# Straight-line attention graph rounded up to 128 edges per node tile: each tile of edges with its own number and its own addition, additions spread over the step

**Profile.** How to read it: one execution, slowest core, us unless ns; L and a number is a source line. 1 busy time by engine, 2 the same in 40 slices (tenths; PEclk the granted TensorE clock), 3 DMA queues, 4 the chain that set the end, 5 groups by cost and what they waited for, 6 DMA issues and landing times. The chain is left out here.

```text
span 9871.6 us, 122082 instructions
## 1 busy us (share of the span) xinstructions
PE 5659.9 (57%) x28403; PEld 4609.5 (47%) x28403; DVE 6046.3 (61%) x16360; ACT 1015.0 (10%) x3251; POOL 4758.1 (48%) x4708
## 2 busy tenths in 40 slices
PE   5868473656666666356565655534555533222997
PEld 3545252455555555245555555523333322222886
DVE  7878357466666666546666666653666655776332
ACT  0000131100000000010000000001111111111221
POOL 2323000477777777247777777721777755000000
PEclk7555697577777777567777777755555555555998
DMA  0000100344444444434444444431222288111000
GB/s 13 3 10 3 35 2 6 89 125 124 126 125 126 124 124 125 54 96 125 125 124 124 125 125 125 124 38 14 37 37 37 37 28 28 57 59 53 0 0 26
DMA packets 419462, 681.08 MB, mean 69 GB/s; under 512 B 95063, under 2 KB 292576, under 8 KB 418873
## 3 DMA queue, kind: packets, MB, share of 16 engines
q0 software_dynamic: 202656, 454.22, 23.8%
q1 hardware_dynamic: 215352, 219.74, 7.0%
q10 hardware_dynamic: 864, 0.39, 0.0%
HBM read 649.63 MB, written 24.40 MB: 68 GB/s over the span
## 5 line engine op out<-in xcount | busy, mean ns | idle before, releaser
L637 POOL DMA_INDIRECT att_kv_e<-kv,gnn_idx x3336 | 3378.3, 1013 | 2104.4 <-POOLq L85 1047.3
L786 PE MATMUL att_ps_sum<-att_vals,att_hot 128*125 128x136 f32 x6672 | 1433.4, 378 | 1780.5 <-DVE att_vals L836 1780.5
L786 PEld LDWEIGHTS att_ps_sum<-att_vals,att_hot 128*125 128x125 f32 x6672 | 1203.9, 260 | 1976.4 <-DVE att_vals L836 1976.4
L637 POOL DMA_INDIRECT max_rows<-rows,gat_idx x1128 | 1067.7, 947 | 821.9 <-POOLq L85 362.1
L812 DVE TENSOR_TENSOR att_prod<-att_ps_q,att_kv_e 128x512 f32<-128x512 f32 x834 | 576.8, 692 | 1414.2 <-DMA att_kv_e<-kv,gnn_idx 1374.1
L775 PE MATMUL att_ps_q<-qs,att_hot_t 125*128 x6672 | 1377.4, 365 | 39.8 <-DVE att_hot_t L825 29.1
L775 PEld LDWEIGHTS att_ps_q<-qs,att_hot_t 125*128 125x128 f32 x6672 | 1272.4, 277 | 96.6 <-issue 95.4
L1553 DVE CUSTOM_DVE_ANT_0 max_junk<-max_far,max_ps_b 125x256 bf16<-125x256 bf16 x2256 | 793.5, 417 | 531.4 <-PE max_ps_b L1517 530.9
L1517 PE MATMUL max_ps_b<-max_a_t,pick_head 12*125 12x256 bf16 x2256 | 553.1, 421 | 187.3 <-ACT max_a_t L1527 187.3
L797 ACT ACTIVATE att_vals<-att_clipped 128x32 f32<-128x32 f32 x834 | 191.3, 229 | 4260.2 <-DVE att_clipped L844 4260.2
L853 DVE TENSOR_TENSOR acc<-acc,att_ps_sum 125x136 f32 x1668 | 486.0, 291 | 140.1 <-DVE acc L853 26.1
(11 more groups left out here) (428 smaller groups left out, 7605.0 us busy)
## 6 DMA issues: line engine op xcount, KB each, us to landing
att_local<-gnn_loc_rows SPq DMA_DIRECT2D x834, 125.0 KB
att_kv_e<-kv,gnn_idx POOLq DMA_INDIRECT x3336, 3.2
max_local<-gat_loc_rows SPq DMA_DIRECT2D x282, 125.0 KB
gs_local<-gat_loc_rows SPq DMA_DIRECT2D x141, 250.0 KB
max_rows<-rows,gat_idx POOLq DMA_INDIRECT x1128, 3.0
kv<-proj_kv_sb SPq DMA_DIRECT2D x100, 125.0 KB
X<-in_x SPq DMA_DIRECT2D x1, 6250.0 KB
out<-X SPq DMA_DIRECT2D x1, 6250.0 KB
```

The lines of the kernel that those rows point to most:

```text
L637: pool.indirect_dma_start(rows(j, e), None, source, bass.IndirectOffsetOnAxis(ap=g.idx[:, t:t + 1], axis=0))\
L786: ins = pe.matmul(ps_sum[j % 2][0:NODE_TILE, p * 256:p * 256 + SUMS], hot[:, j, PAIR * p + e, :], vals[:, j % 2, PAIR * p + e, :], start=e ...
```

**Old kernel.**

| | before |
|---|---|
| median of 3 runs | 9875.42 us (9874.93 to 9877.83) |
| profiled execution, own time | 9873.29 us |
| profiled execution, span | 9871.6 us |
| PE busy, share of the span | 5659.9 us, 57% |
| DVE busy | 6046.3 us, 61% |
| ACT busy | 1015.0 us, 10% |
| POOL busy | 4758.1 us, 48% |

**Reference program.**

```python
def gt_layer(edge_index, embeds, qT, kT, vT, ln_s, ln_b):
    rows, cols = (edge_index[0], edge_index[1])
    n, d = embeds.shape                      # 6250, 128
    hd = d // HEAD                           # 8 heads of 16
    rowE = embeds[rows]
    colE = embeds[cols]
    q = (rowE @ qT).reshape(-1, HEAD, hd)
    k = (colE @ kT).reshape(-1, HEAD, hd)
    v = (colE @ vT).reshape(-1, HEAD, hd)
    att = jnp.clip(jnp.einsum('ehd,ehd->eh', q, k), -10.0, 10.0)
    expAtt = jnp.exp(att)
    attNorm = jax.ops.segment_sum(expAtt, rows, num_segments=n)[rows]
    att = expAtt / (attNorm + 1e-08)
    res = (att[..., None] * v).reshape(-1, d)
    agg = jax.ops.segment_sum(res, rows, num_segments=n)
    ...
```

**Patch.** The graph is told a unit of edge tiles: 1 for the attention graph (edges of a node tile are rounded up to 128), 2 for the other graph as before. The bound of the attention graph becomes 1,620 edge tiles (405 steps a layer, 417 before); that of the other graph stays. The list of node tile numbers has one entry for each edge tile (1,620 in place of 834), made by four small matmuls and two VectorE operations in place of two and one. In `attend` each edge tile's sum has its own PSUM region, VectorE makes four additions a step in place of two, and these stand between the other VectorE operations of the step, one step later than before. TensorE loads its four tile numbers before its waits rather than between its matmuls.

```diff
 class Graph:
-        self.room = RUN - 1 + PAIR * LANES - 1
-        bound = (edges + self.tiles * self.room) // (PAIR * LANES)
-        self.pairs = bound + bound % 2
-        self.edge_tiles = PAIR * self.pairs
+        self.unit = unit
+        self.room = RUN - 1 + unit * LANES - 1
+        bound = (edges + self.tiles * self.room) // (unit * LANES)
+        self.units = -(-bound // 4) * 4
+        self.edge_tiles = unit * self.units
...
 def sort_edges
-            dve.tensor_scalar(past_tile[:], s.pair_no[0:BUCKETS, 0:g.pairs], tile0_t[:, 0:1], None, ALU.is_ge)\
+            dve.tensor_scalar(past_tile[:], s.unit_no[0:BUCKETS, 0:g.units], tile0_t[:, 0:1], None, ALU.is_ge)\
...
-            owners = ps_b[0:1].rearrange("o (a x) -> o a x", a=2)[:, :, 0:g.pairs // 2]
-            dve.tensor_scalar(tiles_sb[:].rearrange("o (a x) -> o a x", a=2), owners, float(g.tiles - 1), None,
-                              ALU.min).then_inc(m["tile_ready"], 1)
+            for h, ps in enumerate(ps_rank):
+                owners = ps[0:1].rearrange("o (a x) -> o a x", a=2)[:, :, 0:g.units // 4]
+                half = tiles_sb[:, h * (g.units // 2):(h + 1) * (g.units // 2)]
+                dve.tensor_scalar(half.rearrange("o (a x) -> o a x", a=2), owners, float(g.tiles - 1), None, ALU.min)\
+                    .then_inc(m["tile_ready"], 1)
...
-            for a in range(2):
-                half = g.pairs // 2
-                ins = pe.matmul(ps_b[0:1, a * 512:a * 512 + half], s.ones16[0:BUCKETS, :],
-                                past_tile[:, a * half:(a + 1) * half], start=True, stop=True)
+            quarter = g.units // 4
+            for a in range(4):
+                ins = pe.matmul(ps_rank[a // 2][0:1, a % 2 * 512:a % 2 * 512 + quarter], s.ones16[0:BUCKETS, :],
+                                past_tile[:, a * quarter:(a + 1) * quarter], start=True, stop=True)
...
 def attend
-        ps_q, ps_sum = psum("ps_q"), psum("ps_sum")
+        ps_q, ps_sum = psum("ps_q"), psum("ps_sum", 2)
...
+        def sums_of(j, e):
+            return ps_sum[j % 2][0:NODE_TILE, e * 256:e * 256 + SUMS]
...
+            def load_tiles(k, r, j):
+                for e in range(GROUP):
+                    tiles_now[e] = node_tile(pe, k * GROUP + e)
...
-                for p in range(GROUP // PAIR):
-                    t = node_tile(pe, k * (GROUP // PAIR) + p)
-                    for e in range(PAIR * p, PAIR * (p + 1)):
-                        ins = pe.matmul(ps_q[j % 2][:, e * D:(e + 1) * D], hot_t[:, j % 2, e * LANES:(e + 1) * LANES],
-                                        at(qs, t), start=True, stop=True)
+                for e in range(GROUP):
+                    ins = pe.matmul(ps_q[j % 2][:, e * D:(e + 1) * D], hot_t[:, j % 2, e * LANES:(e + 1) * LANES],
+                                    at(qs, tiles_now[e]), start=True, stop=True)
...
-                wait(pe, m["added"], 2 * (k - 2) + 2)
-                for p in range(GROUP // PAIR):
-                    for e in range(PAIR):
-                        ins = pe.matmul(ps_sum[j % 2][0:NODE_TILE, p * 256:p * 256 + SUMS],
-                                        hot[:, j, PAIR * p + e, :], vals[:, j % 2, PAIR * p + e, :],
-                                        start=e == 0, stop=e == PAIR - 1)
+                wait(pe, m["added"], GROUP * (k - 2) + GROUP)
+                for e in range(GROUP):
+                    ins = pe.matmul(sums_of(j, e), hot[:, j, e, :], vals[:, j % 2, e, :], start=True, stop=True)
                 ins.then_inc(m["summed"], 1)
-            edge_steps(pe, total, [(-2, add_up), (1, fetch_q)])
+            edge_steps(pe, total, [(1, load_tiles), (-2, add_up), (1, fetch_q)])
...
-            def add_sums(k, r, j):
+            def add_sum(k, j, e):
+                a = at(acc, node_tile(dve, k * GROUP + e))
                 dve.wait_ge(m["summed"], k + 1)
-                for p in range(GROUP // PAIR):
-                    t = node_tile(dve, k * (GROUP // PAIR) + p)
-                    a = at(acc, t)
-                    wait(dve, m["added"], 2 * k + p)
-                    dve.tensor_tensor(a, a, ps_sum[j % 2][0:NODE_TILE, p * 256:p * 256 + SUMS], ALU.add)\
-                        .then_inc(m["added"], 1)
-            edge_steps(dve, total, [(0, dots), (2, near_hot), (0, sum_dots), (-1, weigh), (0, clip), (1, one_hot),
-                                    (-2, add_sums)])
+                wait(dve, m["added"], GROUP * k + e)
+                dve.tensor_tensor(a, a, sums_of(j, e), ALU.add).then_inc(m["added"], 1)
...
+            edge_steps(dve, total, [(0, dots), (-3, add_0), (2, near_hot), (0, sum_dots), (-3, add_1), (-1, weigh),
+                                    (-3, add_2), (0, clip), (1, one_hot), (-3, add_3)])
...
-        gnn = Graph(nc, "gnn", ins["src"], ins["dst"], 200000, NODE_TILE, 6250)
+        gnn = Graph(nc, "gnn", ins["src"], ins["dst"], 200000, NODE_TILE, 6250, 1)
-        gat = Graph(nc, "gat", ei[1], ei[0], 131072, NODE_TILE, 6250)
+        gat = Graph(nc, "gat", ei[1], ei[0], 131072, NODE_TILE, 6250, PAIR)
```

More of the change, by code:

```diff
@@ L56, with __init__ @@
 class Graph:
-    def __init__(self, nc, name, key, other, edges, parts, nodes):
+    def __init__(self, nc, name, key, other, edges, parts, nodes, unit):
         self.name, self.key, self.other = name, key, other
@@ L74, in __init__ @@
         self.loc_rows = nc.dram_tensor(f"{name}_loc_rows", [LANES * LANES * self.chunks], BF16, kind="Internal").ap()
-        self.pair_tile = nc.dram_tensor(f"{name}_pair_tile", [self.pairs], I32, kind="Internal").ap()
+        self.unit_tile = nc.dram_tensor(f"{name}_unit_tile", [self.units], I32, kind="Internal").ap()
         self.bases = nc.dram_tensor(f"{name}_bases", [self.groups, 2, BUCKETS * WIDTH], F16, kind="Internal").ap()
@@ L139, with sort_constants @@
 GROUPS = 80
-def sort_constants(nc, st, pairs):
+def sort_constants(nc, st, units):
     def sb(name, shape, dt=F32):
@@ L152, in sort_constants @@
     s.row_start = sb("row_start", [LANES, SPANS])
-    s.pair_no = sb("pair_no", [LANES, pairs], F16)
+    s.unit_no = sb("unit_no", [LANES, units], F16)
     s.rank = sb("rank", [LANES, LANES], F16)
@@ L171, in _ @@
             count(s.row_start[:], [[RUN * LANES, SPANS]], by=RUN)
-            count(s.pair_no[:], [[1, pairs]])
+            count(s.unit_no[:], [[1, units]])
             chain(pool.memset(s.zeros[:], 0.0))
@@ L229, in sort_edges @@
         past = sb("past", [BUCKETS + 1, blocks, rows], F16)
-        past_tile = sb("past_tile", [BUCKETS, g.pairs], F16)
+        past_tile = sb("past_tile", [BUCKETS, g.units], F16)
         low_dest = sb("low_dest", [LANES, blocks, SPANS])
         dest_sb = sb("dest_sb", [LANES, blocks * SPANS], I32)
-        tiles_sb = sb("tiles_sb", [1, g.pairs], I32)
+        tiles_sb = sb("tiles_sb", [1, g.units], I32)
         place_i, low_i, span_i, slot_i = (sb(x, [p, 2, BLOCK], I32) for x in ("place_i", "low_i", "span_i", "slot_i"))
@@ L268, in _ @@
                     .then_inc(base_in[k % 2], 16)
-            sp.wait_ge(m["tile_ready"], 1)
-            sp.dma_start(g.pair_tile.rearrange("(a n) -> a n", a=1), tiles_sb[:]).then_inc(m["tiles_out"], 16)
+            sp.wait_ge(m["tile_ready"], 2)
+            sp.dma_start(g.unit_tile.rearrange("(a n) -> a n", a=1), tiles_sb[:]).then_inc(m["tiles_out"], 16)
             sp.wait_ge(m["tiles_out"], 16)
@@ L322, in _ @@
             dve.tensor_scalar(rows_i[:], rows_i[:], 4, None, ALU.arith_shift_right)
-            chain(dve.tensor_scalar(tiles_i[:], tiles_i[:], 8, None, ALU.arith_shift_right))
+            chain(dve.tensor_scalar(tiles_i[:], tiles_i[:], 6 + g.unit, None, ALU.arith_shift_right))
             dve.tensor_copy(rows_f[:], rows_i[:])
@@ L336, in _ @@
             dve.tensor_copy(base16[:, 1, :], base_i[:].rearrange("m b w -> m (b w)")).then_inc(m["digits_out"], 1)
-            chain(dve.scalar_tensor_tensor(out=dest[:, 0:BUCKETS], in0=tile0[:, 0:BUCKETS], scalar=float(PAIR * LANES),
+            chain(dve.scalar_tensor_tensor(out=dest[:, 0:BUCKETS], in0=tile0[:, 0:BUCKETS], scalar=float(g.unit * LANES),
                                            in1=sums(2), op0=ALU.mult, op1=ALU.add))
@@ L448, in _ @@
                               start=True, stop=True)
-            for a in range(2):
-                half = g.pairs // 2
-                ins = pe.matmul(ps_b[0:1, a * 512:a * 512 + half], s.ones16[0:BUCKETS, :],
-                                past_tile[:, a * half:(a + 1) * half], start=True, stop=True)
+            quarter = g.units // 4
+            for a in range(4):
+                ins = pe.matmul(ps_rank[a // 2][0:1, a % 2 * 512:a % 2 * 512 + quarter], s.ones16[0:BUCKETS, :],
+                                past_tile[:, a * quarter:(a + 1) * quarter], start=True, stop=True)
             ins.then_inc(m["dests"], 1)
-            pe.wait_ge(m["tile_ready"], 1)
+            pe.wait_ge(m["tile_ready"], 2)
             def permute(k):
@@ L495, in place @@
```

(45 more changed lines are left out.)

**Forecast.** GpSimd, at 1.32 us a gather, was taken to set the pace in the attention layers, with VectorE's waiting absorbing the added additions. Sum: 9875 - 127 - 18 + 16 + 4 = 9750 us, range 9715 to 9795.

**Effect.** The edit saved 1.7% of the run time.

| | before | changed |
|---|---|---|
| median of 8 runs | 9874.38 us (9865.04 to 9880.54) | 9703.25 us (9694.13 to 9706.35) |
| profiled execution, own time | 9873.29 us | 9712.07 us |
| profiled execution, span | 9871.6 us | 9710.1 us |
| VectorE busy | 6046.3 us | 6327.6 us |
| GpSimd busy | 4758.1 us | 4636.3 us |

The changed kernel is faster: its time is 0.9826 of the one before, 95% interval 0.9815 to 0.9837, some 171 us less. That is the forecast direction, but 47 us under the forecast 9750 us and 12 us under the lower end of the range, 9715 us.

The account below looks back on a forecast made before the run.

Parts of the forecast that it names:

- The saving by count: Attention layers: 96 fewer gathers in all (1,668 to 1,620 a layer), at 1.32 us each, take off 127 us.
- The slow end of a layer: Layer ends, all-padding tiles: gathers at 1.64 us lose some 20 us per layer; rounding to 128 about halves it, 18 us off.
- Contention: Gathers beside VectorE's two more additions a step: slowed by its busy time, 32 us over 810 steps, half taken: 16 us.
- The ends: The sort's longer list of numbers and the later last additions cost some 4 us.
- Slower because the additions make the step VectorE's: Attention step: additions between other operations cost 0.7 us each, step about 5.6 us, about 9975 us; chance of slower 0.04.

**Why the direction was right and the size wrong.**

**Main cause.** Fewer gathers. The attention loop is paced by GpSimd, which issues one gather of 128 rows every 1.31 us. Rounding a node tile's edges up to 128 and not to 256 removes 96 gathers of 3,336: 96 x 1.31 = 126 us. Of these 66 were all padding and stood at the end of the layers, where taking them out saved 1.79 us each by the traces. That price is above 1.31 because all lanes of a padding gather fetch row 0: with padding pointed to different rows the kernel before took 9813.2 us in place of 9871.1, the changed one 9671.4 in place of 9703.3, and the distance between the two shrank from 171 to 142 us. So the slow row is some 29 us of the gain by the medians; the profiled executions alone put it at 14, so its size is less sure than its cause. The loop by itself, with an addition for each edge tile on the old table, took 9865.8 us beside 9871.1, which cannot be told from no change. 126, 29 and 5 make 160 us of the 171; the rest is within the spread of the runs.

**The saving by count (forecast 127 us): right.** The forecast took the pace from a stretch in the middle of a layer, where GpSimd almost never waits for a buffer, and checked that VectorE had 1.65 us of waiting a step to give. Both held: with the change VectorE's wait for rows in 600 us fell from 186 to 116 us, and GpSimd's waits for buffers stayed small, 3.7 us before and 1.2 after.

**The slow end of a layer (forecast 18 us): right in kind, too small.** The forecast said that whole tiles of padding run slower and that their stretch halves. It went from 60 gathers to 27 in a layer, and its whole price before was about 29 us a layer (pointing the padding to different rows took 58 us off both), where the forecast had counted 20: it had priced the issuing alone, and not the later landing behind the last gathers.

**Contention (forecast 16 us of loss): wrong, the step that failed.** The forecast shared the time that gathers lose by VectorE's busy time, so that two more additions a step had to slow GpSimd. VectorE's busy time did rise, from 393 to 449 us in 600 (windows of VectorE alone, the kernel before, then the changed one):

```profile
3000.00:3600.00 600.00, 393.14 (x907) 0.74 0.45 124
```

```profile
3000.00:3600.00 600.00, 448.56 (x1146) 0.74 0.46 126
```

But gathers with edges got shorter, 1.317 to 1.310 us each, a gain of 24 us: a swing of 40 us, the largest in the sum. (The forecast put the busy time at 3.9 us a step; 393 us in 113 steps is 3.5, which by its own rule makes the loss 19 us. That is not what failed.) What slows a gather is what VectorE is running when the gather begins. In the traces a gather that began during an addition or a product, which have one operand in PSUM, lost nothing (830 gathers in the kernel before, 1 us in all), and one that began during the reduction, with one operand in SBUF, nothing either. One that began in the weighing, with two operands in SBUF, lost 0.34 us on average before. The loss is what is left of that operation: in the changed kernel gathers that began in the first 0.1 us of the weighing lost 0.43 us (93 gathers), and those that began over 0.5 us into it next to nothing (213).

The spreading moved these operations against the gathers, and put an addition between the weighing and the clip. The sum of what gathers with edges took above 0.95 us each went from 200 to 174 us, which covers the 24 us. Most of the fall lies with the gathers that began in the clip, directly ahead of the comparison: 350 that lost 25 us before, 2 that lost nothing after; what the other operations gained and lost nearly cancels. Two runs back this. With the comparison's constant in PSUM, and its length and place unchanged, the gathers that began during it lost -0.3 us in place of 54.9, and the time fell to 9645.8 us, 0.9761 of the kernel before against 0.9826. With the four additions together at the end of the step VectorE was as busy as with them spread (452 and 449 us in 600), and the gathers lost 209 us in place of 174: 726 of them began in the comparison, where it had been some 170. (There VectorE set the pace, so this is not what made that kernel slower.) The weighing and the near one-hot had no run of their own; that they hold up gathers is read from the traces alone.

The evidence was in the trace of the kernel before: a gather beside an addition took 0.95 us, and one that began at 3308.92, 0.08 us into the weighing below, 1.42. It was read as a share of busy time and not by what each operation reads.

```profile
3308.84 0.68 DVE L836 TENSOR_TENSOR att_vals<-att_kv_e,att_vals 128x512 f32<-128x512 f32 x1
```

In the timeline of the changed kernel it can be seen in two lines:

```profile
3408.50 0.68 DVE L843 TENSOR_TENSOR att_vals<-att_kv_e,att_vals 128x512 f32<-128x512 f32 x1
3408.57 1.43 POOL L640 DMA_INDIRECT att_kv_e<-kv,gnn_idx  x1 [0.30 <-issue]
```

The gather begins 0.07 us into the weighing and takes 0.48 us more than 0.95; the 900 gathers that began while VectorE ran nothing took 0.95 us on average.

The Trainium skill, SBUF — State Buffer, section "Who interferes with whom", says that a VectorE instruction with two SBUF inputs contends with a GpSimd instruction that reads SBUF, and that one with at most one SBUF input, outside some faster modes, does not; the gathers, which read their row numbers from SBUF, agree with it in the weighing, the comparison, the additions, the products and the reduction. The near one-hot, with one SBUF input, cost 0.10 us a gather (436 gathers, 41.5 us before), and no run here shows why.

**The ends (forecast 4 us of loss): too small, 20 us by the profiled executions.** In the middle of a layer other operations stand between the additions; at its end nothing does, and one starts 0.83 us after another, though it takes 0.29. Ahead of each, VectorE loads the number of its node tile into a register, 0.30 us, and by the traces this load begins there only when the addition before has started. Where additions followed each other with no load between, they started 0.43 us apart in the kernel before and 0.50 us with all four together. So the larger part of the gap goes with the register load, though each addition also waits for the one before it, since two may go to the same node tile. From the start of a layer's last gather to that of its last addition it took 24.4 us in the first layer, before 15.4, and 24.3 us in the second, before 14.3. About 3 us of the 20 lie ahead of the first gather; the changed loop on the old table, whose list of numbers is hardly longer, has them too, so the longer list that the forecast named is not their cause.

**Slower because the additions make the step VectorE's (named as the strongest other way): did not come.** The forecast priced it at 0.7 us an addition, register load and waits included, with the additions spread. Spread, they left VectorE 116 us in 600 of waiting for rows. A step set by VectorE came only with all four additions at the end of the step: that kernel took 9866.1 us, 163 more than with the additions spread. VectorE waited 148 us in 600 ahead of the additions, against 22 in the changed kernel, its step became 5.45 us, and GpSimd waited for it. Of the two places tried, the finer rounding gained only with the additions spread.

With the terms as the profiled executions have them, the sum is -39.5 (gathers with edges) - 117.8 (all padding) - 24.4 (pace) + 20.2 (ends) = -161.5 us; the medians lie 171 us apart. The forecast had -145 for the first two, +16 and +4, -125 in all: it missed by 12 us in the gathers that went, by 40 in the contention, and by 16 the other way at the ends, which hid part of the miss.

**What to carry to other kernels.**

Where one engine issues gathers back to back, count the gathers, and count those that fetch only padding apart: they cost an issue each, and more if they all fetch one row. What another engine's added work costs the pacing engine is read from what the work reads and from what runs when a gather begins, not from busy time; here an operand moved to PSUM was worth a third of the whole change. Additions that each need a number loaded into a register should stand apart, with other work between them: together and spread differed by 163 us here. Loading the numbers ahead may do the same; no run tried it.

**What the runs showed of the hardware that was not expected.**

- Many lanes fetching one row of HBM are slower than lanes fetching different rows: the same count of all-padding gathers took 1.67 us each with the DMA engines 0.87 busy, and 1.30 us each with different rows and 0.40 busy.
- A gather that begins during a VectorE comparison of two SBUF operands lost 0.32 us on average (171 gathers, 54.9 us); with one of the operands in PSUM, nothing (169 gathers, -0.3 us).
- In the changed kernel the loss shrank with the time since the operation began: 0.46 us for gathers that began in the first 0.1 us of the comparison (45), 0.22 us at 0.3 to 0.4 us (35).
- A VectorE addition of 0.29 us directly behind another started 0.43 us (kernel before) or 0.50 us (all four together) after it with no register load between the two, and 0.83 us after it with a load of 0.30 us between.
